# Gates multiplied into the second layer's weights in three feed-forward stages

## The chip, the cores and the metric

The kernel runs on the 8 cores of one Trainium2 chip. Each core computes 128 of the 1024 tokens (4 sequences of 32); there is no exchange between cores. The metric is the device time in microseconds of the slowest core, the median of several runs. A difference within about 0.3% can't be told from no change.

## What is computed

A chain of four blocks on x (32 sequences, 32 tokens, 128 features), conditioned by one vector per sequence: an attention block with 16 heads and a mixture of 8 experts, a gated block with two branches, a gated block with one branch, and a graph attention block. The blocks in the middle are four feed-forward stages of one form, called stage 0 to stage 3 here (stage 0 is the pair of branches, both from the same normalised input):

```python
shift, scale, gate = jnp.split(silu(t) @ ada_w + ada_b, 3, axis=1)     # one row per sequence
norm = _layernorm(x) * (1.0 + scale[:, None]) + shift[:, None]
h = gelu(norm @ w1 + b1)
x = x + gate[:, None] * (h @ w2 + b2)                                 # stage 0: masked
```

The hidden width is 256, 256, 128 and 256 in stages 0 to 3. After them comes the graph part: a mask and a bias for each token and each of 20 neighbours (from an integer adjacency input) enter the attention scores as additive offsets, in two directions, before a softmax.

## The kernel before

Every core holds its 128 tokens as the tile `x[:, 0, :]`, tokens on partitions, features along the free dimension. The program is written by hand for each engine; semaphores set the order, and each engine takes its instructions strictly in the order in which they are written. All products are float32; each product of TensorE shows as two records in the trace, and a transpose as one.

Lines 1041 to 1269 are attention and experts. Then comes the loop `for k in range(4)` that stands once in each engine's program: VectorE lines 924 to 961, ScalarE 625 to 637, TensorE 1381 to 1414. One stage runs like this:

- VectorE: statistics of x (L930, L932). ScalarE: logarithm and exponential make the reciprocal root (L629, L631). VectorE: normalisation `fxn` (L934).
- TensorE transposes `fxn` into bank 2 (L1389), then a product that only keeps the engine busy (`stay_busy`, L1034, 256 columns).
- VectorE multiplies by the scale (L938, into `gT`). In the same place it adds the gate's bias to the gate product (L940, `gates[:, k, :]`, one row per token) and copies the share of the next stage (L943).
- TensorE: first layer, one or two chunks of 128 hidden units (L1393). The shift's share has been put into the accumulator ahead (L1371). ScalarE: GELU with bias (L636). TensorE: second layer (L1400) onto the second bias, which `stage_bias` has placed in bank X as a product with the identity (L1216).
- VectorE: accumulator times gate (L957 in stage 0, L959 later), then plus x (L961).
- Between second layer and next transpose TensorE works off the preparations of the next stage: share (L1371), gate product (L1208), the share after that (L1220), `stage_bias` (L1216) and `stay_busy` (L1034).

For the graph part VectorE computes `cond` and `amask` in stage 0 (L949, L951) and `vb` in stage 1 (L953). GpSimd turns them into `aoff` with three small operations (L441, L443, L445). TensorE places `aoff` into four banks by products with the identity, `graph_offsets(r)` (L1378): bank 0 of them in stage 2, bank 1 in stage 3 ahead of the second layer, banks 2 and 3 behind it. Then it transposes x (L1418) and the graph part follows (L1418 to L1462). GpSimd does nothing else in this stretch.

## Time and profile before

| What | Value |
|---|---|
| median of 3 runs | 149.31 us (148.96 to 149.48) |
| profiled execution, time | 148.89 us |
| profiled execution, span of the slowest core (core 0) | 147.0 us |
| spans of the other cores | 144.8 to 146.2 us |
| mean granted TensorE clock, core 0 and all cores | 0.965; 0.965 to 1.000 |
| busy share of core 0: TensorE, VectorE, ScalarE, GpSimd | 90%, 77%, 68%, 28% |

The time of an execution is the span of its slowest core and some 1.9 us around it. In the views, PE is TensorE, PEld its loads of weights, DVE is VectorE, ACT ScalarE and POOL GpSimd. An arrow `<-` in a group names what is written and what is read; in brackets at the end of a line stands how long the engine was idle before it, and what ended that. The four stages fill the time from about 116 us to 135 us of the span; in that stretch the granted clock is at its full level.

### The profile page before, as it was taken

To read this page: it belongs to the slowest core of one execution; us is meant where nothing else is said; L and a number is where in the kernel's file an instruction comes from. 1 tells how busy PE (TensorE), PEld (TensorE's weight loads), DVE (VectorE), ACT (ScalarE), POOL (GpSimd) and SP (SyncE) were. 2 spreads that over 40 slices of the span, in tenths; PEclk is the share of its full clock that TensorE was granted. 3 is DMA by queue.
4 is the path that set the end of the run, shared out by engine and by line. 5 is a ranking of instruction groups with operands and counts; after the bars stand their busy time and mean duration, and the time that the engine had idled before them with its cause. 6 is when DMAs were issued, how large, how long until landed. Compare 5 with 4: busy or idle time off the path is not lost.

```text
span 147.0 us, 4820 instructions; the slowest of 8 cores (144.8 to 147.0 us)
## 1 busy us (share of the span) xinstructions
PE 132.9 (90%) x1935; PEld 94.2 (64%) x1935; DVE 113.5 (77%) x257; ACT 100.6 (68%) x211; POOL 41.2 (28%) x68
## 2 busy tenths in 40 slices
PE   7567999999999989899999999796999999989981
PEld 5344478765565557458667667765998765658751
DVE  0794369499999999999778988879997574644594
ACT  4101255959899698796894995769995487786270
POOL 1627701991516237069252320200000001000000
PEclk9955599999999999999999999999999999999999
DMA  2799997700070521602600000000000000000000
GB/s 69 193 346 322 321 347 221 265 7 9 9 276 4 179 110 21 269 4 33 259 7 0 2 4 4 0 4 0 4 4 0 2 0 0 4 0 0 4 0 18
DMA packets 4077, 12.23 MB, mean 83 GB/s; under 512 B 716, under 2 KB 1368, under 8 KB 3928
## 3 DMA queue, kind: packets, MB, share of 16 engines
q1 hardware_dynamic: 4056, 11.93, 25.1%
q8 instruction: 15, 0.25, 0.7%
q14 instruction: 6, 0.05, 0.1%
HBM read 11.86 MB, written 0.07 MB: 81 GB/s over the span
## 4 chain that ended last, share of the span: by engine, by line
PE 47%; DVE 26%; issue 11%; ACT 10%; DMA 2%; POOL 2%; SPq 0%; DVEq 0%; ACTq 0%; POOLq 0%
PE PS_ALL L1041 12%; PE PS_ALL L1055 5%; DVE cmp L792 4%; DVE qkn L709 4%; ACT kT L501 4%; DVE ss L701 4%; PE PS_ALL L1067 3%; PE PS_ALL L1034 2%; PE PS_ALL L1269 2%; DMA x<-in_x 2%; PE PS_ALL L1400 2%; PE PS_ALL L1090 2%; ACT sq L473 2%; PE PS_ALL L1234 1%; PE PS_ALL L1393 1%
## 5 line engine op out<-in xcount | busy, mean ns | idle before, releaser
L1041 PE MATMUL PS_ALL<-wqk,hT 128*128 128x512 f32 x64 | 35.5, 646 | 0.0
L709 DVE TENSOR_TENSOR qkn<-PS_ALL,rstd 128x512 f32<-128x512 f32 x32 | 21.2, 684 | 5.8 <-ACT rstd L485 5.6
L701 DVE TENSOR_REDUCE ss<-sq 128x8 f32<-128x512 f32 x32 | 21.7, 679 | 4.1 <-ACT sq L473 3.9
L473 ACT ACTIVATE sq<-PS_ALL 128x512 f32<-128x512 f32 x32 | 18.3, 594 | 6.0 <-PE PS_ALL L1041 5.7
L1055 PEld LDWEIGHTS PS_ALL<-early,qkn 128*128 128x128 f32 x128 | 14.3, 142 | 10.5 <-DVE qkn L709 5.7
L1055 PE MATMUL PS_ALL<-early,qkn 128*128 128x128 f32 x128 | 18.3, 277 | 1.5 <-ACT wout_nat L545 0.6
L501 ACT ACTIVATE kT<-PS_ALL,early 64x512 f32<-64x512 f32 x24 | 17.7, 772 | 0.1
L1041 PEld LDWEIGHTS PS_ALL<-wqk,hT 128*128 128x128 f32 x64 | 11.1, 208 | 2.9 <-issue 2.5
L493 ACT ACTIVATE qT<-PS_ALL,early 128x512 f32<-128x512 f32 x16 | 11.6, 776 | 0.2
L523 ACT ACTIVATE hid<-PS_ALL,early 128x128 f32<-128x128 f32 x32 | 8.7, 369 | 1.9 <-PE PS_ALL L1256 1.8
L375 POOL TENSOR_TENSOR smx<-smx,rden 128x512 f32<-128x512 f32 x6 | 6.3, 1048 | 13.0 <-DVE rden L750 13.0
L1067 PEld LDWEIGHTS PS_ALL<-kT,qT 128*32 128x32 f32 x512 | 7.5, 110 | 3.5 <-ACT kT L501 2.3
L1067 PE MATMUL PS_ALL<-kT,qT 128*32 128x64 f32 x512 | 8.8, 220 | 0.8 <-ACT kT L501 0.8
L512 ACT COPY aT<-PS_ALL 128x512 f32<-128x512 f32 x8 | 4.7, 592 | 6.4 <-PE PS_ALL L1090 6.3
L1269 PE MATMUL PS_ALL<-fc,hid 128*128 128x128 f32 x64 | 8.6, 279 | 0.5 <-ACT hid L523 0.5
L479 ACT ACTIVATE vpe<-ss,eps 128x16 f32<-128x16 f32 x16 | 4.9, 308 | 5.9 <-DVE ss L701 5.6
L1256 PE MATMUL PS_ALL<-gT,fc 128*128 128x128 f32 x64 | 8.7, 282 | 0.0
L365 POOL TENSOR_TENSOR sc<-smx 128x256 f32<-128x256 f32 x5 | 3.7, 731 | 18.2 <-ACT smx L507 18.2
L792 DVE TENSOR_TENSOR cmp<-wout_nat,padj 128x1024 bf16<-128x1024 f32 x7 | 8.3, 1219 | 0.0
L1269 PEld LDWEIGHTS PS_ALL<-fc,hid 128*128 128x128 f32 x64 | 7.7, 192 | 0.9 <-issue 0.7
L1256 PEld LDWEIGHTS PS_ALL<-gT,fc 128*128 128x128 f32 x64 | 7.7, 191 | 0.3 <-issue 0.3
L441 POOL TENSOR_SCALAR aoff<-amask 128x40 f32<-128x40 f32 x1 | 0.2, 225 | 25.0 <-DVE amask L951 25.0
(217 smaller groups left out, 269.0 us busy)
## 6 DMA issues: line engine op xcount, KB each, us to landing
fc<-in_fc SPq DMA_DIRECT2D x8, 512.0 KB, 4.3
mid_sb<-in_mid SPq DMA_DIRECT2D x1, 1666.0 KB, 16.0
wqk<-in_wqk SPq DMA_DIRECT2D x4, 256.0 KB, 6.4
rows_sb<-in_rows SPq DMA_DIRECT2D x1, 774.0 KB, 18.6
mid_sb<-in_ada SPq DMA_DIRECT2D x1, 512.0 KB, 7.5
wout_nat<-in_wout_nat SPq DMA_DIRECT2D x1, 512.0 KB, 9.2
wv_nat<-in_wv_nat SPq DMA_DIRECT2D x1, 512.0 KB, 10.2
wv<-in_wv SPq DMA_DIRECT2D x1, 512.0 KB, 11.4
```

Of the source, the lines that this page charges most:

```text
L473: AC(sq[:, c % 2, :], qk_bank(c), ACT.Square).then_inc(sq_done, 1)
L493: AC(qT[:, rs, :], heads_bank(g, r).rearrange("p (r t) -> p r t", r=4), ACT.Identity, scale=col("qn_g"), bias=col("qn_b")).then_inc(t_copi ...
L501: last = AC(kT[hs, rs, :, par, :], heads_bank(g, r)[hs, :].rearrange("p (r b t) -> p r b t", r=4, t=N), ACT.Identity, scale=col("kn_g")[hs ...
L523: AC(hid[:, e % NHID, c, :], hid_bank(e)[:, P * c:P * (c + 1)], ACT.Gelu_apprx_tanh, bias=col(f"b1_{e}_{c}")).then_inc(hid_done, 1)
L701: V.tensor_reduce(ss[:, 8 * c:8 * (c + 1)], sq[:, c % 2, :].rearrange("p (h d) -> p h d", d=HD), AX.X, ALU.add).then_inc(ss_done, 1)
L709: V.tensor_tensor(heads(qkn[:, cs]), heads(qk_bank(c)), over(rstd[:, 8 * c:8 * (c + 1)], 8, HD), ALU.mult).then_inc(qkn_done, 1)
L792: V.tensor_tensor(cmp[:, g, :, :], own_p[:, :, :], over(padj[:, g, :], E, P) if g else ordered[:, :, :], ALU.is_lt).then_inc(cmp_done, 1)
L1041: M(qk_bank(c), hT[:, P * g:P * (g + 1)], wqk[:, CH * c:CH * (c + 1)], start=True, stop=True).then_inc(qk_mm, 1)
L1055: last = TR(heads_bank(g, r)[:, P * j:P * (j + 1)], qkn[:, CH * r + P * j:CH * r + P * (j + 1)], ident)
L1067: last = M(S0[bs, :].rearrange("p (u r m) -> p u r m", u=2, m=N)[:, :, r, :], qT[:, r, bs], kT[:, r, b, :, :], start=True, stop=True)
L1256: last = M(hid_bank(e)[:, P * c:P * (c + 1)], fc1[:, e, P * c:P * (c + 1)], gT[:, :], start=True, stop=True)
L1269: last = M(out_of(e), hid[:, e % NHID, c, :], fc2[:, e, c, :], start=(c == 0), stop=(c == DC - 1))
```

## The change

In stages 1 to 3 the gate is no longer multiplied with the accumulator. Since every sequence has one gate row, TensorE broadcasts the four gate rows of the core's sequences over all partitions (`broadcast_gates`, in place of some of the `stay_busy` products and, in stage 0, behind the first layer). VectorE adds the gate's bias and writes `gate_rows` (128x512). GpSimd multiplies the second layer's weights by them, one copy per sequence (`gated_weights`, 128x512 per chunk), and the second bias by the gates (`gated_bias`). The second layer is then one product per chunk and sequence, with 32 columns of hidden activations as weights. Gated bias and the tokens themselves enter the same accumulator as products with the identity (`stage_bias`, now between first and second layer). The accumulator, in bank X or in bank 4 by turns (`stage_sum`), is then the new x; the next stage's statistics and normalisation read it there, and a copy into `x` is made beside them. Stage 0 keeps its multiply and add.

The sums `cond` and `amask` move from stage 0 to stage 3; `graph_offsets(1)`, in stage 3 ahead of the second layer, is now the first that waits for `aoff`, and `graph_offsets(0)` moves behind the transpose of the graph part. Some semaphores are merged, with new counts (left out below, apart from `aoff_done`).

```diff
+        gate_rows = wqk[:, 0:GB * D].rearrange("p (b d) -> p b d", d=D)
+        gated_at = {1: 4 * D, 2: 12 * D, 3: 4 * D}
+        gated = lambda k, c: wqk[:, gated_at[k] + GB * D * c:gated_at[k] + GB * D * (c + 1)].rearrange("p (b d) -> p b d", d=D)
...
+        GATE_ROWS = tb(1)
+        stage_sum = lambda k: X[:, 0:D] if k % 2 == 0 else tb(0)[:, 0:D]
...
+            def gated_weights(k):
+
+                if k == 1:
+                    pool.wait_ge(d_mid, 16)
+                    pool.wait_ge(d_rows, 16)
+                if k == 3:
+                    pool.wait_ge(f_2, 2)
+                pool.wait_ge(rows_done, k)
+                for c in range(CHUNKS[k]):
+                    PT(gated(k, c), mid(f"f2w{k}", c).unsqueeze(1).to_broadcast([P, GB, D]), gate_rows, ALU.mult).then_inc(gated_done, 1)
+
+            def gated_bias(k):
+                pool.wait_ge(gadd_done, k + 1)
+                PT(gates[:, k, :], gates[:, k, :], row(f"f2b{k}"), ALU.mult).then_inc(fbias_done, 1)
+
+            for k in range(1, 4):
+                gated_weights(k)
+                gated_bias(k)
+
             pool.wait_ge(amask_done, 1)
-            PS(aoff[:, :], amask[:, :], -NEG, NEG, ALU.mult, ALU.add).then_inc(aneg_done, 1)
+            PS(aoff[:, :], amask[:, :], -NEG, NEG, ALU.mult, ALU.add).then_inc(aoff_done, 1)
             pool.wait_ge(vb_done, 1)
-            PS(vb[:, :], vb[:, :], row("b_bias"), 0.0, ALU.add, ALU.add).then_inc(aneg_done, 1)
-            pool.wait_ge(aneg_done, 2)
+            PS(vb[:, :], vb[:, :], row("b_bias"), 0.0, ALU.add, ALU.add).then_inc(aoff_done, 1)
+            pool.wait_ge(aoff_done, 2)
             PT(aoff[:, :], aoff[:, :], vb[:, :], ALU.add).then_inc(aoff_done, 1)
...
+            def add_gate_bias(k):
+                dve.wait_ge(gate_mm, k + 1)
+                V.tensor_tensor(gates[:, k, :], GATE, row(f"gb{k}"), ALU.add).then_inc(gadd_done, 1)
+
             for k in range(4):
                 if k == 0:
                     dve.wait_ge(comb_done, WEIGHED)
+                elif k == 1:
+                    dve.wait_ge(f_res, 1)
                 else:
-                    dve.wait_ge(f_res, k)
-                V.bn_stats(fst[:, :], x[:, 0, :]).then_inc(f_stat, 1)
+                    dve.wait_ge(f_2, k)
+                V.bn_stats(fst[:, :], x[:, 0, :] if k < 2 else stage_sum(k - 1)).then_inc(f_stat, 1)
                 dve.wait_ge(f_stat, k + 1)
                 V.bn_aggr(fmv[:, :], fst[:, :]).then_inc(f_mv, 1)
+                if k > 1:
+                    V.tensor_copy(x[:, 0, :], stage_sum(k - 1)).then_inc(f_res, 1)
+                if k > 0:
+                    add_gate_bias(k)
                 dve.wait_ge(f_rstd, k + 1)
-                V.tensor_scalar(fxn[:, :], x[:, 0, :], fmv[:, 0:1], frstd[:, 0:1], ALU.subtract, ALU.mult).then_inc(f_norm, 1)
+                V.tensor_scalar(fxn[:, :], x[:, 0, :] if k < 2 else stage_sum(k - 1), fmv[:, 0:1], frstd[:, 0:1], ALU.subtract,
+                                ALU.mult).then_inc(f_norm, 1)
                 dve.wait_ge(f_t, k + 1)
                 if k == 0:
                     dve.wait_ge(scale_done, 1)
                 V.tensor_tensor(seqs(fh[:, :]), seqs(bank(2)[:, 0:P]), per_seq(scale[:, k, :]), ALU.mult).then_inc(f_h, 1)
-                dve.wait_ge(gate_mm, k + 1)
-                V.tensor_tensor(gates[:, k, :], GATE, row(f"gb{k}"), ALU.add).then_inc(gadd_done, 1)
+                if k == 0:
+                    add_gate_bias(k)
                 if k < 3:
+                    dve.wait_ge(rows_mm, k + 1)
+                    need(dve, gated_done, sum(CHUNKS[1:k + 1]))
+                    V.tensor_tensor(gate_rows, GATE_ROWS.rearrange("p (b d) -> p b d", d=D), row(f"gb{k + 1}").unsqueeze(1).to_broadcast([P, GB, D]),
+                                    ALU.add).then_inc(rows_done, 1)
                     dve.wait_ge(share_mm, k + 2)
                     V.tensor_copy(share[:, k + 1, 0:HIDDEN[k + 1]], LATER_SHARE[:, 0:HIDDEN[k + 1]]).then_inc(share_done, 1)
+                if k == 1:
+                    dve.wait_ge(adj_done, 2)
+                    V.tensor_reduce(vb[:, :], adjw[:, :].rearrange("p (k l) -> p k l", l=L), AX.X, ALU.add).then_inc(vb_done, 1)
                 if k == 3:
+                    V.tensor_reduce(cond[:, :], adjf[:, :].rearrange("p (k l) -> p k l", l=L), AX.X, ALU.add).then_inc(cond_done, 1)
+                    dve.wait_ge(cond_done, 1)
+                    V.tensor_scalar(amask[:, :], cond[:, :], 0.0, None, ALU.is_gt).then_inc(amask_done, 1)
                     dve.wait_ge(qw_mm, 1)
                     V.tensor_copy(qW[:, :], QW).then_inc(qW_done, 1)
                 if k == 0:
-                    dve.wait_ge(adj_done, 2)
-                    V.tensor_reduce(cond[:, :], adjf[:, :].rearrange("p (k l) -> p k l", l=L), AX.X, ALU.add).then_inc(cond_done, 1)
-                    dve.wait_ge(cond_done, 1)
-                    V.tensor_scalar(amask[:, :], cond[:, :], 0.0, None, ALU.is_gt).then_inc(amask_done, 1)
-                if k == 1:
-                    V.tensor_reduce(vb[:, :], adjw[:, :].rearrange("p (k l) -> p k l", l=L), AX.X, ALU.add).then_inc(vb_done, 1)
-                dve.wait_ge(f_2, k + 1)
-                dve.wait_ge(gadd_done, k + 1)
-                if k == 0:
+                    dve.wait_ge(f_2, 1)
+                    dve.wait_ge(gadd_done, 1)
                     V.scalar_tensor_tensor(ft[:, :], X[:, 0:D], maskf[:, 0:1], gates[:, k, :], ALU.mult, ALU.mult).then_inc(f_resm, 1)
-                else:
-                    V.tensor_tensor(ft[:, :], X[:, 0:D], gates[:, k, :], ALU.mult).then_inc(f_resm, 1)
-                dve.wait_ge(f_resm, k + 1)
-                V.tensor_tensor(x[:, 0, :], ft[:, :], x[:, 0, :], ALU.add).then_inc(f_res, 1)
-
-
+                    dve.wait_ge(f_resm, 1)
+                    V.tensor_tensor(x[:, 0, :], ft[:, :], x[:, 0, :], ALU.add).then_inc(f_res, 1)
+
+            dve.wait_ge(f_2, 4)
+            V.tensor_copy(x[:, 0, :], stage_sum(3)).then_inc(f_res, 1)
...
-                need(pe, f_resm, k)
-                M(X[:, 0:D], ident, row(f"f2b{k}"), start=True, stop=False)
+                if k == 0:
+                    M(X[:, 0:D], ident, row("f2b0"), start=True, stop=False)
+                else:
+                    pe.wait_ge(fbias_done, k)
+                    M(stage_sum(k), ident, gates[:, k, :], start=True, stop=False, skip_group_check=True)
+                    pe.wait_ge(f_res, k)
+                    M(stage_sum(k), ident, x[:, 0, :], start=False, stop=False, skip_group_check=True)
+
+            def broadcast_gates(k, bs):
+
+                need(pe, rows_done, k - 1)
+                for b in bs:
+                    last = M(GATE_ROWS[:, D * b:D * (b + 1)], siluT[:, b:b + 1].to_broadcast([P, P]), mid(f"gate{k}"), start=True, stop=True)
+                if bs[-1] == GB - 1:
+                    last.then_inc(rows_mm, 1)
...
-                if r == 0:
-                    pe.wait_ge(aoff_done, 1)
+                if r == 1:
+                    pe.wait_ge(aoff_done, 3)
...
-                stay_busy(bank((k + 1) % 2), 1, 2 * P)
+                if k < 3:
+                    broadcast_gates(k + 1, (0, 1) if k == 0 else (2, 3))
+                else:
+                    stay_busy(bank((k + 1) % 2), 1, 2 * P)
                 pe.wait_ge(f_h, k + 1)
                 for c in range(CHUNKS[k]):
                     M(stage_bank(k, c)[:, 0:P], mid(f"f1w{k}", c), fh[:, :], start=False, stop=True).then_inc(f_1, 1)
-                if k == 2:
-                    graph_offsets(0)
+                if k == 0:
+                    broadcast_gates(1, (2, 3))
+                else:
+                    stage_bias(k)
                 if k == 3:
+                    pe.wait_ge(rows_done, 3)
                     graph_offsets(1)
+                need(pe, gated_done, sum(CHUNKS[1:k + 1]))
                 for c in range(CHUNKS[k]):
                     pe.wait_ge(f_gelu, sum(CHUNKS[:k]) + c + 1)
-                    last = M(X[:, 0:D], fhid[:, c, :], mid(f"f2w{k}", c), start=False, stop=(c == CHUNKS[k] - 1))
+                    if k == 0:
+                        last = M(X[:, 0:D], fhid[:, c, :], mid(f"f2w{k}", c), start=False, stop=(c == CHUNKS[k] - 1))
+                    else:
+                        for b in range(GB):
+                            bs = slice(N * b, N * (b + 1))
+                            last = M(stage_sum(k)[bs, :], fhid[:, c, bs], gated(k, c)[:, b, :], start=False, stop=(c == CHUNKS[k] - 1),
+                                     skip_group_check=True)
                 last.then_inc(f_2, 1)
                 if k == 3:
                     pe.wait_ge(gadd_done, 4)
...
                     later_share(k + 2)
                 else:
                     M(QW, cond_tok[:, :, :].rearrange("p b t -> p (b t)"), mid("wsq"), start=True, stop=True).then_inc(qw_mm, 1)
-                stage_bias(k + 1)
-                stay_busy(bank(k % 2), 1, 2 * P)
+                if k < 2:
+                    broadcast_gates(k + 2, (0, 1))
+                else:
+                    stay_busy(bank(k % 2), 1, 2 * P)
             pe.wait_ge(f_res, 4)
             TR(bank(2)[:, 0:P], x[:, 0, :], ident).then_inc(vt_mm, 1)
-            stay_busy(bank(1), 1, 2 * P)
+            graph_offsets(0)
```

## Rows read from the trace of the kernel before

**Rows 1.** Chain of waits, one changeover (start us, us, what; end of stage 1)

```profile
125.02 0.41 PE PS_ALL L1371 x2
...
126.38 0.42 PE PS_ALL L1216 x2
...
126.79 0.43 PE PS_ALL L1034 x2
```

**Rows 2.** Timeline, same changeover (start us, us, engine, line, operation, shapes, count)

```profile
125.06 0.29 DVE L959 TENSOR_TENSOR ft<-PS_ALL,gates 128x128 f32<-128x128 f32 x1 [0.94 <-PE PS_ALL L1400]
...
125.71 0.29 DVE L930 BATCH_NORM_STATS2 fst<-x 128x6 f32<-128x128 f32 x1
```

**Rows 3.** Timeline, the next changeover, end of stage 2

```profile
129.47 0.29 DVE L959 TENSOR_TENSOR ft<-PS_ALL,gates 128x128 f32<-128x128 f32 x1 [1.07 <-PE PS_ALL L1400]
...
131.62 0.14 PEld L1389 LDWEIGHTS PS_ALL<-early,fxn 128*128 128x128 f32 x1 [0.66 <-DVE fxn L934]
```

**Rows 4.** Timeline, stage 3 and the step into the graph part

```profile
131.99 0.29 DVE L938 TENSOR_TENSOR gT<-PS_ALL,scale 128x128 f32<-128x128 f32 x1 [0.42 <-PE PS_ALL L1389]
...
132.93 0.62 ACT L636 ACTIVATE fhid<-PS_ALL,early 128x128 f32<-128x128 f32 x2 [0.43 <-PE PS_ALL L1393]
...
133.35 0.56 PEld L1400 LDWEIGHTS PS_ALL<-mid_sb,fhid 128*128 128x128 f32 x4
...
133.82 0.97 PEld L1378 LDWEIGHTS PS_ALL<-aoff,early 128*128 128x128 f32 x8
...
134.80 0.14 PEld L1418 LDWEIGHTS PS_ALL<-early,x 128*128 128x128 f32 x1
```

**Rows 5.** Groups by line and shape (count, busy us, mean ns, idle before)

```profile
L709 DVE TENSOR_TENSOR qkn<-PS_ALL,rstd 128x512 f32<-128x512 f32 x32 | 21.2, 684 | 5.8 <-ACT rstd L485 5.6
...
L375 POOL TENSOR_TENSOR smx<-smx,rden 128x512 f32<-128x512 f32 x6 | 6.3, 1048 | 13.0 <-DVE rden L750 13.0
...
L417 POOL TENSOR_TENSOR rows_sb<-rows_sb 128x128 f32<-128x128 f32 x1 | 0.5, 458 | 0.0
```

**Rows 6.** Timeline, stage 0 and its end

```profile
118.60 0.71 PE L1393 MATMUL PS_ALL<-gT,mid_sb 128*128 128x128 f32 x4
...
118.66 0.40 DVE L943 COPY share<-PS_ALL 4x256 f32<-4x256 f32 x1
...
120.33 0.35 DVE L957 SCALAR_TENSOR_TENSOR ft<-PS_ALL,maskf,gates 128x128 f32<-128x128 f32 x1 [0.53 <-PE PS_ALL L1400]
...
120.72 0.29 DVE L961 TENSOR_TENSOR x<-ft,x 128x128 f32<-128x128 f32 x1
...
122.15 0.35 DVE L934 TENSOR_SCALAR fxn<-x,fmv,frstd 128x128 f32<-128x128 f32 x1 [0.60 <-ACT frstd L631]
```

**Rows 7.** Timeline, preparation of the graph offsets

```profile
118.99 0.59 DVE L949 TENSOR_REDUCE cond<-adjf 128x40 f32<-128x440 f32 x1
...
119.89 0.23 POOL L441 TENSOR_SCALAR aoff<-amask 128x40 f32<-128x40 f32 x1 [25.04 <-DVE amask L951]
...
124.21 0.44 POOL L443 TENSOR_SCALAR vb<-vb,rows_sb 128x40 f32<-128x40 f32 x1 [4.10 <-DVE vb L953]
...
124.74 0.27 POOL L445 TENSOR_TENSOR aoff<-aoff,vb 128x40 f32<-128x40 f32 x1
```

**Rows 8.** Timeline, GpSimd beside VectorE during group attention

```profile
93.80 1.05 POOL L375 TENSOR_TENSOR smx<-smx,rden 128x512 f32<-128x512 f32 x1 [7.31 <-DVE rden L750]
...
94.38 0.51 DVE L776 TENSOR_TENSOR prob<-gsub,grden 128x24 f32<-128x24 f32 x1
```

**Rows 9.** Timeline, start of the kernel, VectorE and GpSimd

```profile
5.44 1.79 DVE L676 TENSOR_SCALAR xn<-x,mv,rstd 128x128 f32<-128x128 f32 x1 [0.38 <-POOL rstd L359]
...
5.35 1.80 POOL L382 MEMSET kT<- 128x2048 f32 x1
```

**Rows 10.** Timeline of TensorE, scores in 32-column tiles

```profile
85.92 1.10 PE L1067 MATMUL PS_ALL<-kT,qT 128*32 128x64 f32 x64
...
86.95 0.66 PE L1090 MATMUL PS_ALL<-early,smx 128*128 128x128 f32 x4
```

49 lines of the change are left out of this document (25 added, 24 removed).

## The prediction

> **What bounds the kernel now.** I read the page first. TensorE is busy for 90% of the span and VectorE for 77%, but these are averages over very different stages, so they don't price this change. What counts is the stretch from about 116 us to 135 us, in which four feed-forward stages of one 128x128 tile follow each other and no engine has a backlog. I read it in the chain of waits and then in the timeline, engine by engine. In the chain, the end of stage 1 belongs to TensorE: after the second layer come the share product (L1371), the gate product, the next share, the bias product (L1216, 0.42 us) and the clock filler (L1034, 0.43 us), and only then the transpose of the next stage, 2.20 us after 125.02 [rows 1]. In the timeline the VectorE path of the same changeover is just as long: gate multiply at 125.06, add, statistics at 125.71, then normalisation [rows 2]. So two paths are tied here, and taking 0.65 us (125.71 less 125.06) off one gives only what the other allows. At the end of stage 2 it is the VectorE path alone that sets the time: gate multiply at 129.47, transpose at 131.62 [rows 3].
>
> **Removed, stages 1 to 3.** Gate multiply and token add go away: 0.65 us on the VectorE path [rows 2]. The bias product leaves TensorE's queue between stages, 0.42 us [rows 1]. The filler's 256 columns in that place become two gate broadcasts of 128 columns; a product with 128 columns of weights costs TensorE 0.24 us (four of the offset products, 0.97 us) [rows 4], two 0.49 us against the filler's 0.43 us [rows 1]. End of stage 1: TensorE gives 0.42 less 0.06 us, VectorE 0.65 us; the smaller one counts, **-0.36 us**. End of stage 2: VectorE's path bounds, **-0.65 us**, with TensorE next and close behind. The statistics and the normalisation now read PSUM; I price that at nothing, as the qkn multiply that reads 128x512 from PSUM shows no penalty (684 ns for four times the columns of a 0.29 us operation) [rows 2, 5]. The copy of the tokens and the gate add (0.3 us each at most) stand in the time in which ScalarE computes the reciprocal root: VectorE waited 0.60 us for it [rows 6]. That just fits; if it doesn't, 0.1 us per stage is late. The two new accumulations of tokens and gated bias (0.49 us together) stand between first and second layer, where TensorE waits for the GELU anyway; if that cover were gone, they would cost their 0.49 us a stage.
>
> **Added in stage 0.** Two more broadcasts follow the first layer, whose two products start at 118.60 and take 0.49 us. They end at 119.58 and are readable some 0.22 us later (the busy time of that group, 0.71 us, less 0.49 us) [rows 4, 6]. VectorE then adds the gate bias over 128x512 from PSUM, 0.68 us by the qkn row [rows 5], until 120.48. The share copy comes behind it and takes 0.33 us until the next can start [rows 6, 7], so stage 0's gate multiply starts near 120.74 instead of 120.33: +0.41 us, since VectorE works in order and the second layer is done by then [rows 6].
>
> Behind it stands the token add, which reads two tensors in SBUF. GpSimd by then multiplies the weights: 128x512 with a broadcast operand took it 1.05 us [rows 5], so chunk 0 runs from 120.58 to 121.63. What happens then is in the trace: a 128x24 multiply of two SBUF tensors began at 94.38 while such a GpSimd operation ran (93.80 to 94.85) and ended at 94.89, 0.51 us, just after it [rows 8]. So the token add, which would end at 121.42, ends at 121.67, against 121.01 before: +0.66 us. The normalisation reads and writes SBUF. Such an operation (L676) took 1.79 us against 0.35 us while GpSimd's memset ran, and ended 0.08 us behind it [rows 6, 9]. It would start at 122.81. GpSimd's chunk 1 ends at 122.72 and the gated bias (0.46 us) [rows 5] at 123.18, so the normalisation ends at 123.26 against 122.50: **+0.76 us** for stage 0 in all. If neither operation were held up, only the 0.41 us would be left and the whole sum would be 0.35 us smaller: 150.2 us, one bound. The Trainium skill, SBUF — State Buffer, section "SBUF: two separate sides", calls the pair of ports that VectorE and GpSimd share an exclusive lock, held for a whole instruction, which a VectorE operation with two SBUF inputs or in a two-port mode needs. It speaks against putting this work on GpSimd; by it the sum is the one above.
>
> Later GpSimd work (stage 2's weights, 1.05 us, stage 3's, 2.1 us) lies beside VectorE operations that read PSUM, and its results are wanted more than 1 us after they are ready. In stage 1 the second layer needs both chunks at about 125.0; they are there by 122.8.
>
> **The second layer** becomes four products of 32 columns of weights per chunk. The nearest row is the scores: 64 such records of 64 moving columns in 1.03 us until the next group starts, 16 ns each [rows 10]; for 128 columns 32 ns, eight records 0.26 us per chunk, where one whole product takes 0.24 us. In stages 1 and 2 this waits for the GELU as before, so I count nothing. The other bound is no overlap at all: 4 x 0.24 = 0.97 us per chunk. I take the row of the same tile form.
>
> **Moved into stage 3.** Here lies the largest term. The graph offsets `graph_offsets(1)` stood after the first layer of stage 3 before, too, but their data were ready 7 us earlier. Now cond and amask are computed behind the scale multiply of stage 3, then GpSimd needs three operations, and TensorE waits for the third (`aoff_done` 3) in front of `graph_offsets(1)` and so of the second layer. With t as the start of the scale multiply: cond starts at t+0.2 (estimated: the multiply lasts 0.29 us and neighbours overlap a little); from cond to GpSimd's first operation it took 0.90 us; that one 0.23 us; from the second to the third 0.53 us; the third 0.27 us; the handover 0.05 us [rows 7]. Together t+2.18. Two of the offset products take half of 0.97 us, 0.49 us [rows 4], so the second layer starts at t+2.67. Before, it started at 133.35, t+1.36, as soon as the GELU was done [rows 4]: **+1.31 us**. Nothing covers it: behind the waiting instruction on TensorE stand the offset products, the second layer, the remaining offsets and the transpose that opens the graph part. The second layer itself: two chunks, 0.52 us and 0.17 us for the change of tile form, since both GELUs are long done, against 0.47 us from its start to the next load (133.82): **+0.22 us** [rows 4]. The 0.17 us is what the share product, alone in its tile form, takes above a whole one (0.41 less 0.24 us) [rows 1]. After the second layer, offsets 2 and 3 hold TensorE for 0.97 us, as before [rows 4]; VectorE's final copy (0.3 us in place of multiply and add, 0.65 us) is done well before that, so its gain of 0.35 us is **not** realised. `graph_offsets(0)` replaces a filler of like length: nothing.
>
> The other edits merge semaphores and change no order of work: nothing.
>
> **Sum:** +0.76 - 0.36 - 0.65 + 1.31 + 0.22 = **+1.28 us**. On the profiled execution: span 147.0 us to 148.3 us, time 148.89 us to 150.2 us. This execution lies 0.42 us below the median of the runs, 149.31 us; I put the difference on the median: **150.6 us**.
>
> **Rivals.**
> - *The offsets don't hold TensorE up.* If the graph offsets were ready by t+0.87 (1.36 less 0.49), the 1.31 us would vanish, and 149.3 us would remain; if the token add and the row add of stage 0 were also hidden (0.76 us), 148.5 us, **faster**. Its mechanism is VectorE and GpSimd finishing cond to aoff inside the GELU time; it decides from the point where aoff is ready at t+0.87. For it: VectorE and GpSimd are otherwise idle there. Against: five operations in series with their measured durations are longer than the GELU path [rows 4, 7]. 148.5 to 149.3 us.
> - *GpSimd keeps the ports over both chunks.* No row shows what happens when a second GpSimd operation is queued while VectorE waits. If it goes first, the token add ends only with chunk 1, 1.05 us later [rows 5]; the normalisation then starts at 123.8 and finds GpSimd idle or in the bias. Some 0.9 us more: 151.5 us.
> - *The narrow products don't overlap.* 0.7 us more for the last chunk of stages 1 and 2 each and 1.4 us in stage 3: 153.4 us. Against: the scores row [rows 10]. The Trainium skill, TensorEngine Tiling (Array Packing), "Key Properties", says that a change of tiling mode drains the engine; by it a second change counts too, behind the second layer of stage 3, and the time would be 150.8 us.
> - *The change doesn't do what it says*, so that VectorE's path is no shorter: bn_stats on PSUM waits for f_2 as the gate multiply did, so this would need a slow PSUM read, for which I see nothing; it would add 1.07 us, and I give it no chance of its own.
>
> **How the numbers follow.** Forecast (150.0 to 151.2 us) 0.60; offsets not held up 0.18, of which 0.10 is faster and 0.08 the same; both chunks 0.12; no overlap 0.05; the rest, 0.05, near no change, if several terms are each a little too large. What a measurement can tell from no change is about 0.3%, 0.45 us. Faster 0.11, same 0.12, slower 0.77. The range from 149.4 to 151.9 us takes in the bound without the lock (150.2), the second rival (151.5) and part of the small terms; below it lies the first rival, above it the third.
>
> **What would show it.** In stage 3 TensorE idle for about 0.9 us ahead of the offset products, released by GpSimd's aoff (L445 before). A token add of stage 0 longer than 0.29 us, ending with GpSimd's first weight chunk. Gate multiplies and adds gone from stages 1 to 3; from the second layer's end to the next transpose some 1.85 us at the end of stage 1 and 1.5 us at the end of stage 2. Eight records per chunk within 0.3 us. The prediction fails if the offsets' wait is shorter than 0.5 us, or if the narrow products take 0.97 us a chunk.

## The result and the profile after

| | before | after |
|---|---|---|
| median of 4 runs each | 149.39 us (148.96 to 150.72) | 152.54 us (151.87 to 153.29) |
| profiled execution, time | 148.89 us | 152.07 us |
| its span, slowest core | 147.0 us (core 0) | 150.2 us (core 4) |

The changed kernel takes 1.0196 times as long (95% interval 1.0111 to 1.0282), 3.15 us by the medians. The forecast was 150.6 us: the sign is right, but the forecast +1.28 us is less than half of the 3.15 us, and 152.54 us lies above the range. Executions in a slower state (one die over 1% longer than the other at a lower clock, or a time over 1.5% above the kernel's fastest) are left out of the ratios and medians of the experiments.

First the spans and granted clocks of the cores of the kernel after:

```profile
core 0: 147.0 us, clock 0.998
...
core 4: 150.2 us, clock 0.955
core 5: 149.2 us, clock 0.977
```

The cores differ by over 3 us, though all do the same work. Part of that lies ahead of the stages, in both kernels: the first scale multiply starts at 118.08 on core 4 and at 116.23 on core 0; before, at 118.25 on the slowest core (core 0) and at 116.05 on core 1. The rest lies in the stages, so I read every core. The measure used from here on is an **interval**: the time from one scale multiply (`gT`, L938 before, L974 after) to the next, for the last one to the transpose product that opens the graph part (L1418, L1484). All of them come from the timelines of the eight cores.

| Interval, us | before, all 8 cores | after, 6 cores at full clock | after, core 4 | after, core 5 |
|---|---|---|---|---|
| stage 0 to 1 | 4.67 | 5.85 | 5.96 | 6.00 |
| stage 1 to 2 | 4.67 | 4.27 | 5.50 | 5.23 |
| stage 2 to 3 | 4.41 | 4.01 | 4.01 | 4.01 |
| stage 3 to graph part | 2.81 | 4.48 | 4.48 | 4.48 |
| sum | 16.56 | 18.61 | 19.95 | 19.72 |

From that transpose to the start of VectorE's last operation (L1016, L1054) it is 9.96 us before (134.81 to 144.77, core 0) and 9.90 us after (134.84 to 144.74, core 0). So 2.05 - 0.06 = 2.0 us are in every core, and cores 4 and 5 lose 1.3 and 1.1 us on top. The slowest core decides, and here it is one that came late into the stages and lost the clock as well. The predicted changes of the four intervals were +0.76, -0.36, -0.65 and +1.53 us; measured are +1.18, -0.40, -0.40 and +1.67 us.

**End of stage 0.** The timeline of core 4 (VectorE, GpSimd and TensorE) answers to [rows 6]:

```profile
119.62 0.69 DVE L980 TENSOR_TENSOR wqk<-PS_ALL,rows_sb 128x512 f32<-128x512 f32 x1 [1.05 <-PE PS_ALL L1265]
120.23 0.40 DVE L983 COPY share<-PS_ALL 4x256 f32<-4x256 f32 x1
120.48 2.54 POOL L455 TENSOR_TENSOR wqk<-mid_sb,wqk 128x512 f32<-128x512 f32 x2 [25.81 <-DVE wqk L980]
120.56 0.33 DVE L996 SCALAR_TENSOR_TENSOR ft<-PS_ALL,maskf,gates 128x128 f32<-128x128 f32 x1
120.69 0.52 PEld L1422 LDWEIGHTS PS_ALL<-tokens_of,share 4*128 4x128 f32 x4 [0.76 <-DVE share L983]
...
120.92 0.97 DVE L998 TENSOR_TENSOR x<-ft,x 128x128 f32<-128x128 f32 x1
...
122.99 0.45 POOL L459 TENSOR_TENSOR gates<-gates,rows_sb 128x128 f32<-128x128 f32 x1
...
123.04 0.48 DVE L969 TENSOR_SCALAR fxn<-x,fmv,frstd 128x128 f32<-128x128 f32 x1 [0.42 <-ACT frstd L656]
123.57 0.14 PEld L1440 LDWEIGHTS PS_ALL<-early,fxn 128*128 128x128 f32 x1 [1.00 <-DVE fxn L969]
```

The token add takes 0.97 us instead of 0.29 us and ends at 121.89. Two GpSimd products take 2.54 us, so the first ends near 121.75: the add ends 0.14 us behind it, and 1.13 us ahead of the end of the second one (123.02). The normalisation takes 0.48 us and ends 0.08 us behind the gated bias (123.44), as in [rows 9]. TensorE waits 0.76 us for the share and 1.00 us for the normalised rows; before, it had no wait over 0.44 us there:

```profile
118.25 0.29 DVE L938 TENSOR_TENSOR gT<-PS_ALL,scale 128x128 f32<-128x128 f32 x1 [0.42 <-PE PS_ALL L1389]
...
122.55 0.14 PEld L1389 LDWEIGHTS PS_ALL<-early,fxn 128*128 128x128 f32 x1 [0.44 <-DVE fxn L934]
```

These waits are idle time ahead of a load of weights; ahead of the products themselves they are 0.57 and 0.81 us. The page's group gives the price of the GpSimd product, and the [rows 5] group beside it is unchanged. The third line is a group of the page before, one product of two full tensors:

```profile
L455 POOL TENSOR_TENSOR wqk<-mid_sb,wqk 128x512 f32<-128x512 f32 x5 | 6.3, 1273 | 29.8 <-DVE wqk L980 29.8
...
L381 POOL TENSOR_TENSOR smx<-smx,rden 128x512 f32<-128x512 f32 x6 | 6.3, 1047 | 13.0 <-DVE rden L775 13.0
...
L365 POOL TENSOR_TENSOR sc<-smx 128x256 f32<-128x256 f32 x5 | 3.7, 731 | 18.2 <-ACT smx L507 18.2
```

**The clock.** Time by slices of 5 us, core 4 (columns: slice, length, busy us and count of PE, PEld, DVE, ACT and POOL, granted clock, DMA share, GB/s):

```profile
120.00:125.00 5.00, 3.62 (x21) 2.85 (x20) 3.38 (x10) 2.66 (x4) 2.95 (x3) 0.87 0.02 3
125.00:130.00 5.00, 5.00 (x40) 3.74 (x39) 2.96 (x10) 3.80 (x6) 1.72 (x2) 0.79 0.00 0
130.00:135.00 5.00, 4.78 (x35) 3.41 (x35) 3.47 (x11) 3.95 (x7) 3.14 (x5) 1.00 0.00 0
```

The same for TensorE alone, in slices of 0.5 us around the transpose at 123.57 (slice, length, busy us and count, granted clock, DMA share, GB/s):

```profile
123.00:123.50 0.50, 0.00 (x0) 1.00 0.00 0
123.50:124.00 0.50, 0.43 (x2) 0.66 0.00 0
124.00:124.50 0.50, 0.50 (x5) 0.50 0.00 0
```

The clock falls at the end of the second wait, after TensorE stood idle for 0.81 us, and is back at 1.00 by 127.5; core 0 has the same waits and shows 1.00 throughout. Over the interval from stage 1 to 2 it averages 0.72 on core 4 and 0.77 on core 5, so for part of that time it was at 1.2 instead of 2.4 GHz. There is nothing like it in these stages before.

**Ends of stages 1 and 2**, timeline of core 0, which keeps its clock; they answer to [rows 2] and [rows 3]:

```profile
123.66 1.28 ACT L652 ACT_TABLE_LOAD   x1
...
124.23 0.30 DVE L961 BATCH_NORM_STATS2 fst<-PS_ALL 128x6 f32<-128x128 f32 x1 [0.31 <-PE PS_ALL L1463]
...
125.52 0.41 DVE L969 TENSOR_SCALAR fxn<-PS_ALL,fmv,frstd 128x128 f32<-128x128 f32 x1 [0.18 <-ACT frstd L656]
125.98 0.14 PEld L1440 LDWEIGHTS PS_ALL<-early,fxn 128*128 128x128 f32 x1
...
127.67 1.28 ACT L652 ACT_TABLE_LOAD   x1
...
128.28 0.30 DVE L961 BATCH_NORM_STATS2 fst<-PS_ALL 128x6 f32<-128x128 f32 x1 [0.47 <-PE PS_ALL L1463]
...
128.96 0.29 ACT L654 ACTIVATE fvpe<-fmv,eps 128x1 f32<-128x1 f32 x1
129.29 0.20 ACT L656 ACTIVATE frstd<-fvpe 128x1 f32<-128x1 f32 x1
129.31 0.29 DVE L951 TENSOR_TENSOR gates<-PS_ALL,rows_sb 128x128 f32<-128x128 f32 x1 [0.34 <-PE PS_ALL L1246]
...
129.53 0.41 DVE L969 TENSOR_SCALAR fxn<-PS_ALL,fmv,frstd 128x128 f32<-128x128 f32 x1
129.99 0.14 PEld L1440 LDWEIGHTS PS_ALL<-early,fxn 128*128 128x128 f32 x1 [0.46 <-DVE fxn L969]
```

Gate multiply and token add are gone and the statistics start at once. At the end of stage 1 TensorE reaches its transpose without a wait. But the normalisation ends at 125.93, only 0.05 us ahead of the load, which is the same handover as at the end of stage 2, where TensorE does wait. The table load held the root up here too: it ends at 124.94 and `fvpe` starts at 124.95, though the statistics were complete at 124.74 (L963). So both paths end together, and no run shows which of them decides. At the end of stage 2 it is 1.71 us from the statistics to the transpose; in the kernel before it was 1.50 us, from this line to the transpose at 131.62 in [rows 3]:

```profile
130.12 0.29 DVE L930 BATCH_NORM_STATS2 fst<-x 128x6 f32<-128x128 f32 x1
```

Two things are late together: the table load ends at 128.95 and only then `fvpe` runs, and the gate add waits 0.34 us for TensorE and stands ahead of the normalisation.

**Stage 3**, timeline of core 4, answers to [rows 4] and [rows 7]:

```profile
133.55 0.29 DVE L974 TENSOR_TENSOR gT<-PS_ALL,scale 128x128 f32<-128x128 f32 x1 [0.42 <-PE PS_ALL L1440]
133.76 0.60 DVE L988 TENSOR_REDUCE cond<-adjf 128x40 f32<-128x440 f32 x1
...
134.66 0.22 POOL L466 TENSOR_SCALAR aoff<-amask 128x40 f32<-128x40 f32 x1 [0.94 <-DVE amask L990]
...
135.51 0.27 POOL L470 TENSOR_TENSOR aoff<-aoff,vb 128x40 f32<-128x40 f32 x1
135.89 0.52 PEld L1429 LDWEIGHTS PS_ALL<-aoff,early 128*128 128x128 f32 x4 [1.03 <-issue]
135.93 0.64 PE L1429 MATMUL PS_ALL<-aoff,early 128*128 128x80 f32 x4 [0.87 <-POOL aoff L470]
136.50 0.38 PEld L1463 LDWEIGHTS PS_ALL<-wqk,fhid 128*32 128x32 f32 x16
...
137.07 0.97 PEld L1429 LDWEIGHTS PS_ALL<-aoff,early 128*128 128x128 f32 x8 [0.20 <-issue]
```

TensorE waits 0.87 us for the third GpSimd operation. With t = 133.55 the offsets start at t+2.34 (forecast t+2.18), the second layer at t+2.95 (t+2.67). The 16 narrow products take 0.57 us until the next load. Both GELUs had ended by 135.1.

### The profile page after: what moved, and what is told of

The parts are those of the page before. It is cut to its first block, busy times and chain, and to the rows that moved or that the text cites. A ratio compares the mean times of both kernels' runs of the same rounds, so it can differ in the third digit from the quotient of the medians.

```text
span 150.2 us, 4929 instructions; the slowest of 8 cores (146.7 to 150.2 us)
## 1 busy us (share of the span) xinstructions
PE 134.6 (90%) x1983; PEld 97.2 (65%) x1983; DVE 115.4 (77%) x257; ACT 100.7 (67%) x211; POOL 48.8 (32%) x76
## 4 chain that ended last, share of the span: by engine, by line
PE 45%; DVE 27%; issue 11%; ACT 9%; POOL 2%; DMA 2%; SPq 0%; DVEq 0%; POOLq 0%; ACTq 0%
PE PS_ALL L1079 12%; PE PS_ALL L1093 5%; DVE cmp L817 4%; DVE qkn L734 4%; ACT kT L526 4%; DVE ss L726 4%; PE PS_ALL L1105 3%; PE PS_ALL L1320 2%; PE PS_ALL L1265 2%; DMA x<-in_x 2%; PE PS_ALL L1128 2%; ACT sq L498 2%; PE PS_ALL L1285 1%; PE PS_ALL L1429 1%; PE PS_ALL L1447 1%
## 5 line engine op out<-in xcount | busy, mean ns | idle before, releaser
L455 POOL TENSOR_TENSOR wqk<-mid_sb,wqk 128x512 f32<-128x512 f32 x5 | 6.3, 1273 | 29.8 <-DVE wqk L980 29.8
```

## The experiments

The line numbers in the fences are those of each kernel. Where an experiment has one timed execution, its conclusion rests on the intervals, which repeat from core to core within 0.02 us at full clock.

### The kernel after once more (s0)

No edit.

> The changed kernel unedited, for a narrower ratio and for the spread over cores. Between the starts of the scale multiplies of stages 0, 1, 2 and 3 and the transpose that opens the graph part, cores at full clock took 5.85, 4.27, 4.01 and 4.48 us after the change (before: 4.67, 4.67, 4.41, 2.81), a sum of +2.05 us. Theory (fixed delays alone): every core shows these four intervals again and the time is about 1.4% above before. Rival (a clock drop on top, seen on 2 of 8 cores in stage 1): at least one core again has a stage 1 longer than 5 us with a granted clock below 0.8 in it, and the time is 1.8 to 2.3% above before.

Measured: 151.24 us against 148.69 us before, ratio 1.0167 (1.0112 to 1.0222). That lies between the 1.4% of the theory and the 1.8% of the rival; the trace decides for the rival. Six cores have the intervals of the table within 0.01 us. Now cores 4 and 6 lose the clock: 6.00 us, then 5.25 and 5.31 us, at a mean clock of 0.77 and 0.75. The fixed part repeats; the drop takes now these cores, now those. Of the 2.55 us, 2.0 us are the fixed part.

### The offsets early again (s1)

```diff
@@ GpSimd, behind gated_bias(2), out of the place behind stage 3
+                if k == 2:
+                    pool.wait_ge(amask_done, 1)
+                    PS(aoff[:, :], amask[:, :], -NEG, NEG, ALU.mult, ALU.add).then_inc(aoff_done, 1)
...
@@ VectorE: cond and amask behind stage 0's gate add, out of stage 3
+                    V.tensor_reduce(cond[:, :], adjf[:, :].rearrange("p (k l) -> p k l", l=L), AX.X, ALU.add).then_inc(cond_done, 1)
```

> cond and amask back in stage 0, where VectorE stands idle for about 1.05 us before the gate rows, and GpSimd's three aoff operations between the gated bias of stage 2 and the weights of stage 3. Theory (TensorE waits in stage 3 for aoff, 1.03 us in the trace): the interval from stage 3's scale multiply to the graph transpose falls from 4.48 to 3.4 to 3.5 us, the other three stay within 0.1 us. Rival (the second layer of stage 3 is late because of its weights or the tile change): less than 0.3 us is gained.

Measured: the last interval is 3.37 us on every core instead of 4.48 us, -1.11 us, just below the 3.4 us expected; the others are as in the kernel after. One execution took 150.73 us, with the clock lower on cores 0, 1 and 7 (5.52, 5.51 and 5.20 us from stage 1 to 2). In the timeline (TensorE's products, core 1) the offsets now follow the tokens' product at once:

```profile
134.43 0.39 PE L1261 MATMUL PS_ALL<-x,early 128*128 128x128 f32 x2
134.66 0.57 PE L1431 MATMUL PS_ALL<-aoff,early 128*128 128x80 f32 x4
135.16 0.65 PE L1465 MATMUL PS_ALL<-wqk,fhid 128*32 128x128 f32 x16
```

The wait for `aoff` was 1.11 us of stage 3's price. What is left, 0.56 us over 2.81 us, is the two offset products ahead of the second layer, where gated bias and tokens have taken the GELU's time, and the narrow products.

### Stage 0's sum in PSUM (s2)

```diff
+        ft0, x1 = X[:, D:2 * D], X[:, 2 * D:3 * D]
+        stage_in = lambda k: x[:, 0, :] if k == 0 else x1 if k == 1 else stage_sum(k - 1)
...
-                    V.scalar_tensor_tensor(ft[:, :], X[:, 0:D], maskf[:, 0:1], gates[:, k, :], ALU.mult, ALU.mult).then_inc(f_resm, 1)
+                    V.scalar_tensor_tensor(ft0, X[:, 0:D], maskf[:, 0:1], gates[:, k, :], ALU.mult, ALU.mult).then_inc(f_resm, 1)
                     dve.wait_ge(f_resm, 1)
-                    V.tensor_tensor(x[:, 0, :], ft[:, :], x[:, 0, :], ALU.add).then_inc(f_res, 1)
+                    V.tensor_tensor(x1, ft0, x[:, 0, :], ALU.add).then_inc(f_resm, 1)
```

> Stage 0's gate multiply and token add write to PSUM, and stage 1 reads there, so that token add and normalisation each have at most one SBUF tensor as input and GpSimd's weights run on beside them. Theory (both operations wait for the ports that GpSimd holds): the token add falls from 0.97 to 0.3 us, stage 1's normalisation from 0.48 to 0.41 us, and the interval from stage 0 to stage 1 from 5.85 to 5.0 to 5.2 us. Rival (the token add is long for another reason, such as its own semaphore): both stay as they are, 5.85 us.

Measured: 149.33 us in one execution; first interval 5.13 us on all cores, -0.72 us. Timeline, core 0:

```profile
119.63 2.49 POOL L457 TENSOR_TENSOR wqk<-mid_sb,wqk 128x512 f32<-128x512 f32 x2 [25.81 <-DVE wqk L982]
...
120.08 0.30 DVE L1000 TENSOR_TENSOR PS_ALL<-PS_ALL,x 128x128 f32<-128x128 f32 x1
...
121.53 0.41 DVE L971 TENSOR_SCALAR fxn<-PS_ALL,fmv,frstd 128x128 f32<-128x128 f32 x1 [0.23 <-ACT frstd L658]
122.00 0.14 PEld L1442 LDWEIGHTS PS_ALL<-early,fxn 128*128 128x128 f32 x1 [0.27 <-DVE fxn L971]
```

Same sums, same GpSimd work beside them: with one operand and the result in PSUM the add is not held up (0.30 us). The Trainium skill, SBUF — State Buffer, section "Who interferes with whom", says that a VectorE instruction with two SBUF inputs contends with a GpSimd instruction that reads SBUF and one with at most one such input, outside the two-port modes, does not; 0.97 and 0.30 us agree. 5.13 us is also, within 0.01 us, the bound without the lock of the prediction (4.67 + 0.41) plus 0.06 us, by which the normalisation from PSUM is longer (0.41 for 0.35 us).

### Fillers at the end of stage 0 (s3)

```diff
                     broadcast_gates(k + 2, (0, 1))
+                    if k == 0:
+                        stay_busy(bank(0), 2, 2 * P)
```

> Two more filler products of 256 columns (0.43 us each) in the idle time of TensorE at the end of stage 0, about 1 us before stage 1's transpose. Theory (the idle time is what precedes the clock drop that some cores show in stage 1): no core has a granted clock under 0.95 in stage 1, the intervals stay 5.85 and 4.27 us on all cores, and the time is 0.5 to 1.0 us below that of the unedited changed kernel in this call. Rival (the drop has nothing to do with that idle time): some cores still show a stage 1 of more than 5 us and the time is the same within 0.3 us.

Measured: 150.31 us (149.94 to 151.04), ratio to before 1.0108 (1.0065 to 1.0152), and by the medians 0.93 us below s0 on the same chip (the intervals of the two ratios overlap). All eight cores of its profile keep a clock of 1.00 in the stages, and their intervals are 5.86, 4.27, 4.01 and 4.48 us: nothing is gained at full clock, only the drop is gone. The spans of all executions say the same: in seven of the nine of the unedited kernel (the first four and s0) the slowest core took 149.4 us or more, in none of the six here more than 149.2 us. The products fill the hole ahead of the transpose (TensorE, core 4):

```profile
120.65 0.71 PE L1265 MATMUL PS_ALL<-mid_sb,siluT 128*128 128x128 f32 x4
121.20 1.03 PE L1072 MATMUL PS_ALL<-fc,early 128*128 128x256 f32 x4
122.17 0.33 PE L1440 MATMUL PS_ALL<-early,fxn 128*128 128x128 f32 x1
```

### The idle time alone, in the kernel before (s10)

```diff
                 if k == 0:
+                    for n in range(2):
+                        V.tensor_reduce(vb[:, :], adjf[:, :].rearrange("p (k l) -> p k l", l=L), AX.X, ALU.add).then_inc(cond_done, 1)
+                        dve.wait_ge(cond_done, n + 2)
                     V.scalar_tensor_tensor(ft[:, :], X[:, 0:D], maskf[:, 0:1], gates[:, k, :], ALU.mult, ALU.mult).then_inc(f_resm, 1)
```

> The kernel before with two more reductions of 128x440 on VectorE (0.59 us each) in front of stage 0's gate multiply, which only keep TensorE waiting for about 1.2 us more at the end of stage 0; no folding, no weights on GpSimd. Theory (it is TensorE's idle time there that brings the lower clock): the interval from stage 0 to 1 is 5.8 to 6.0 us, and some cores show a granted clock under 0.95 in stage 0 or 1 with a stage 1 of more than 5 us; the time is 1.2 us above before and up to 1 us more for the clock. Rival (the drop comes from the changed kernel's own work, such as the broadcast products or GpSimd's multiplies): all cores keep the full clock in the stages and stage 1 stays at 4.67 us.

Measured: 150.64 us (149.46 to 150.91), ratio 1.0125 (1.0052 to 1.0198). Six cores: 5.95, 4.66, 4.41 and 2.81 us. Cores 2 and 5: 6.10 us, then 5.08 and 5.53 us, at a mean clock of 0.88 and 0.75. TensorE's products on core 0 show the idle time, which is the same on all six cores at full clock:

```profile
120.84 0.49 PE L1219 MATMUL PS_ALL<-rows_sb,early 128*128 128x128 f32 x2 [0.37 <-DVE ft L960]
121.16 0.60 PE L1037 MATMUL PS_ALL<-fc,early 128*128 128x256 f32 x2
122.66 0.33 PE L1392 MATMUL PS_ALL<-early,fxn 128*128 128x128 f32 x1 [0.90 <-DVE fxn L934]
```

No gate is folded here, no narrow product, no weights on GpSimd. So idle time of TensorE at this place is enough to bring the drop to some cores. On core 5 the clock falls in the second wait, on core 2 already behind the first (0.37 us), 1.6 us ahead of the transpose. With s3 the cause is tested from both sides, with one profile each; the trace adds the moment: on all 11 cores of the changed kernel that lost the clock in the profiles (counted below), it fell between 0.6 us ahead of the transpose that ends the second wait and 0.1 us behind it.

### ScalarE's tables, the gate add, and both (s4, s8, s9)

s4 leaves out the table load ahead of stage 3's root; s8 puts the gate add of stages 2 and 3 behind the normalisation; s9 has both edits.

```diff
-                nc.scalar.preload_act_table_set("natural_log_exp_and_others")
+                if k < 3:
+                    nc.scalar.preload_act_table_set("natural_log_exp_and_others")
...
-                if k > 0:
+                if k == 1:
                     add_gate_bias(k)
                 dve.wait_ge(f_rstd, k + 1)
...
+                if k > 1:
+                    add_gate_bias(k)
                 dve.wait_ge(f_t, k + 1)
```

> In stage 3 ScalarE's logarithm and exponential are replaced by Identity and the table load ahead of them is left out, so stage 3 is normalised wrongly; nothing else changes. Theory (after the GELU of stage 2 the table load of 1.28 us ends only at 132.14 in the trace, later than the statistics, and holds the logarithm up by 0.14 us): the interval from stage 2 to stage 3 falls from 4.01 to 3.85 to 3.90 us on every core. Rival (the statistics from PSUM are slow, or TensorE bounds): it stays at 4.01 us.

> In stages 2 and 3 the gate add (gate product plus bias) moves from ahead of the normalisation to behind it. In the changed kernel's trace, at the end of stage 2, it waited 0.34 us for TensorE's gate product and started at 129.31 on core 0, while the root was ready at 129.49; the normalisation started at 129.53. Theory (two bounds of equal length: the root behind ScalarE's table load, and the gate add in VectorE's queue): moving the gate add alone leaves the interval from stage 2 to 3 at 3.95 to 4.01 us. Rival (the gate add alone bounds): it falls to 3.8 us. The interval from stage 1 to 2, which TensorE's queue sets, stays at 4.27 us for both.

> As the kernel before it in this call, and also without the table load and with Identity in place of logarithm and exponential in stage 3, so that stage's normalisation is wrong. Theory (two equal bounds): only with both gone does the interval from stage 2 to 3 fall, from 4.01 to 3.80 to 3.87 us. Rival (neither is a bound; TensorE's queue or PSUM reads are): it stays at 3.97 us or more.

| | interval stage 2 to 3 |
|---|---|
| after | 4.01 us |
| s4, no table load | 3.99 to 4.00 us |
| s8, gate add later | 4.00 to 4.01 us |
| s9, both | 3.87 or 3.88 us, all cores |

My theory for s4, that the table load alone bounds, fell: in its timeline the gate add still waits 0.34 us for TensorE's product. s8 alone moves nothing either, as the root then comes last. Only both together bring 0.14 us. Two paths are tied. The single times (149.97, 150.84 and 151.01 us) say little here: none of the cores of s4 lost the clock in the stages, one did in s8 and one in s9.

### A second layer of whole products (s7)

```diff
-                        for b in range(GB):
-                            bs = slice(N * b, N * (b + 1))
-                            last = M(stage_sum(k)[bs, :], fhid[:, c, bs], gated(k, c)[:, b, :], start=False, stop=(c == CHUNKS[k] - 1),
-                                     skip_group_check=True)
+                        last = M(stage_sum(k), fhid[:, c, :], gated(k, c)[:, 0, :], start=False, stop=(c == CHUNKS[k] - 1),
+                                 skip_group_check=True)
```

> The changed kernel with one whole product per chunk in the second layer of stages 1 to 3, all sequences with the gates of sequence 0, so the values are wrong; weights, waits and the rest as they are. Theory (narrow products overlap four at a time, 0.26 us per chunk against 0.24, and a change of tile form costs about 0.1 to 0.2 us): the intervals of stages 1, 2 and 3 fall by less than 0.2 us each. Rival (narrow products run one by one): they fall by 0.7, 0.7 and 1.4 us.

Measured: 5.85, 4.27, 4.03 and 4.19 us; 152.44 us in one execution, with the clock lower on cores 6 and 7. So four narrow products per chunk cost nothing in stages 1 and 2 and 0.29 us in stage 3, where less than 0.2 us was expected. In the trace of s7 the offset products take 0.45 us to the next load and the second layer 0.44 us; in the kernel after it is 0.61 and 0.57 us. So 0.16 us lie ahead of the narrow products and 0.13 us in them. They overlap: no such 0.7 us per chunk as in the third rival. The Trainium skill, TensorEngine Tiling (Array Packing), "Key Properties", lets the engine drain at a change of tiling mode; with one change (0.17 us) the prediction had 0.22 us, with two it would be 0.39 us, and 0.29 us lies between them.

### The offset products moved in the kernel before (s6)

```diff
-                stay_busy(bank((k + 1) % 2), 1, 2 * P)
+                if k < 3:
+                    stay_busy(bank((k + 1) % 2), 1, 2 * P)
+                else:
+                    graph_offsets(1)
...
-            stay_busy(bank(1), 1, 2 * P)
+            graph_offsets(3)
```

> The kernel before with the offset placements of banks 1 and 3 moved to filler places, without any folding. Theory (its last changeover is bound by gate multiply and token add on VectorE, 0.67 us, as much as by the offsets): the interval from stage 3 to the graph transpose stays at 2.7 to 2.81 us, and the others are unchanged. Rival (the offsets alone were the bound): it falls to 2.5 us, and the combined kernel owes its last interval to the placements rather than to folding.

Measured: 148.02 us in one execution, with intervals of 4.66, 4.66, 4.41 and 2.81 us: unchanged. So the offset products don't set the end of stage 3 there. What does is by reading of the trace VectorE's gate multiply and add ahead of the graph's transpose; no run took these away alone.

### All of it put together (s5)

The kernel after with the edits of s1 and s2, the share copied ahead of the gate rows, and the offset products spread over the places of fillers:

```diff
                 if k < 3:
+                    dve.wait_ge(share_mm, k + 2)
+                    V.tensor_copy(share[:, k + 1, 0:HIDDEN[k + 1]], LATER_SHARE[:, 0:HIDDEN[k + 1]]).then_inc(share_done, 1)
                     dve.wait_ge(rows_mm, k + 1)
...
-                    stay_busy(bank((k + 1) % 2), 1, 2 * P)
+                    pe.wait_ge(rows_done, 3)
+                    graph_offsets(1)
...
                     graph_offsets(2)
-                    graph_offsets(3)
                     break
...
-            stay_busy(bank(1), 1, 2 * P)
+            graph_offsets(3)
```

> The stage 0 sum in PSUM, the offsets' data early, the share copy ahead of the gate rows, and the four offset placements in places where fillers or the final copy stand anyway: bank 1 behind stage 3's transpose, bank 2 behind the second layer, bank 0 behind the graph transpose, bank 3 in place of the filler before the graph's keys. Theory (the terms add up): intervals of 4.8 to 5.0, 4.27, 4.01 and 2.5 to 2.6 us, 0.7 to 1.0 us less than the kernel before on every core, no core with a granted clock under 0.95 in the stages, ratio 0.993 to 0.996. Rival (the folding costs as much elsewhere as it gives, or the offset placements show up later): the ratio is 1.000 or above.

Measured: **147.52 us** (146.92 to 148.09, 8 runs) against 148.62 us of the kernel before, ratio **0.9933 (0.9908 to 0.9958)**, so it is faster than the kernel before by 0.7%. Intervals: 4.81 or 4.82, 4.27, 4.01 and 2.52 or 2.53 us, 15.62 us in sum against 16.56 us before, clock 1.00 on all cores in the stages. Its timeline (core 7, the slowest) shows stage 3 without a hole ahead of offsets and second layer:

```profile
130.06 0.33 PE L1444 MATMUL PS_ALL<-early,fxn 128*128 128x128 f32 x1
...
130.22 0.58 PE L1433 MATMUL PS_ALL<-aoff,early 128*128 128x80 f32 x4
...
131.87 0.64 PE L1465 MATMUL PS_ALL<-wqk,fhid 128*32 128x128 f32 x16
```

The last interval is 0.29 us shorter than before, where s6 gained nothing: folding does bring its 0.3 us to stage 3 as soon as nothing else is in the way.

## Why the prediction was wrong in its size

The step that failed outright is a term that the sum lacks: what TensorE's clock does behind the longer wait, about 1 us on the slowest core. The other 0.7 us are terms of the wrong size: stage 0 (0.42 us too little), the end of stage 2 (0.25 us too much gain) and stage 3 (0.14 us too little), against 0.1 us in the other direction (0.04 us at the end of stage 1, 0.06 us in the graph part).

- **End of stage 1, -0.36 us:** measured -0.40 us. TensorE's queue gives that, as forecast, but VectorE's path gives no more: its statistics start 0.64 us earlier (2.79 us behind the scale multiply before, 2.15 us after), and from there to the transpose it takes 1.75 us in place of 1.51 us, 0.18 us of it for the table load and 0.06 us for the normalisation. The 0.65 us that the prediction gave this path was not there; that the size came right hid it.
- **End of stage 2, -0.65 us: too much.** Measured is -0.40 us. The step named TensorE as next and did not look at ScalarE: its table load ends at 128.95 and the root cannot start earlier. Nor did it see that the gate add, priced at nothing because it fits into the root's time, waits itself for a product. s9 gives 0.14 us back, and the normalisation from PSUM, priced at nothing, costs 0.06 us (0.41 for 0.35 us). -0.40 - 0.14 - 0.06 = -0.60 us; the statistics start 0.60 us earlier than before, not 0.65 us. From the second layer's end to the transpose it is 1.84 us at the end of stage 1 (forecast 1.85 us) and 1.77 us here (forecast 1.5 us).
- **Stage 0, +0.76 us: too little.** Measured is +1.18 us. The order of VectorE's queue was right: the gate multiply starts 2.08 us behind the scale multiply before (118.25 to 120.33), and 2.48 us after, +0.40 us (forecast +0.41). The sum as it is written gives 120.81 rather than 120.74, +0.48 us; the 0.07 us are the overlap of the gate rows with the copy behind them (0.69 us long, 0.61 us from start to start), which it does not name. The lock was right too (s2). Wrong was the length of the GpSimd product, 1.05 us from a row whose second operand repeats one value over 32 columns. The operand that repeats here (`mid`) repeats whole rows of 128 columns, and the product takes 1.27 us. That is the price of two full tensors: such products stood in the page of the kernel before with 0.46 us for 128 columns and 0.73 us for 256, which carried on in a line gives 1.28 us for 512 (an estimate). With the later end of the product and a handover of 0.14 us in place of 0.04 us, the add ends 1.05 us late, not 0.66 us; the normalisation loses 0.13 us, not 0.10 us.
- **Stage 3, +1.53 us:** measured +1.67 us. Place and cause hold; of the sizes two errors partly cancel. The second layer starts 1.59 us later than before (t+2.95 against t+1.36), not 1.31 us: the offsets are there 0.16 us later than forecast, and the two offset products take 0.61 us to the next load, not 0.49 us. From its start to the next load the second layer takes 0.57 us against 0.47 us, +0.10 us and not +0.22 us. s1 takes back 1.11 us of the 1.59 us, as the products ahead of the second layer cost their time even without the wait; s7 puts the whole price of the narrow form at 0.29 us.
- **The missing term: TensorE's clock, about 1 us.** The sum of the errors so far is 2.0 - 1.28 = 0.7 us; the rest of the 3.15 us, 1.1 us, is put down to the slowest core's drop to the lower clock in stage 1 (1.3 and 1.1 us on cores 4 and 5 of the profile). By other times it is less: 0.5 us in s0 (2.55 less 2.0 us), 0.93 us between s0 and s3, as the core that loses the clock is not always the one that comes last into the stages. The prediction took the clock as given. It priced how late VectorE makes TensorE and not what TensorE's idle time does afterwards, though its own sum made that wait longer (0.44 us before the transpose in the kernel before, 1.00 us after) and took the bias product out of that place.
- **Rivals.** Offsets not held up: false (0.87 us of wait). Both chunks under one lock: false, since the add ended 1.1 us before the second product did. Narrow products without overlap: false. This one, with 153.4 us, lay nearest to the measured time (0.9 us), and 151.5 us of both chunks was next (1.0 us); both were wrong in their mechanism. That the change does not do what it says: false, multiplies and adds are gone (its 1.07 us should be 1.01 us by the sum, 0.36 + 0.65 us).

What stays open: stage 3 of the kernel after has a like hole (0.87 us ahead of the offsets), and no core lost its clock behind it in any profile. Nor did a run show what picks the cores. In the seven profiles that keep stage 0 as the change has it and add no filler there (after, s0, s1, s4, s7, s8 and s9), 11 of 56 cores lost the clock there; in s2, s3 and s5 none of 24. In s4, one of the seven, no core did, so one profile without a drop proves little by itself. s2 alone, with one profile, doesn't prove that the lock's removal is enough for the clock.

## What to carry to other kernels

Before work goes to GpSimd, list the VectorE operations that will run beside it and have both inputs in SBUF; give them an operand and the result in PSUM (as s2 did), and price the GpSimd operation from a row with the same kinds of operands. When an edit makes TensorE wait, or takes out work that kept it busy, count the wait and then ask what a lower clock costs behind it on the slowest core. Where a path is shortened, name two next ones, table loads of ScalarE included: here 0.65 us became 0.40 us.

## What the runs showed of the hardware that was not expected

- The lower clock cost 1.1 to 1.3 us of the stages (cores 4 and 5) after TensorE had waited twice at the end of stage 0, 0.57 us (0.76 us for weight loads) and 0.81 us (1.00 us), on up to three of eight cores; in s10 one core lost it behind a wait of 0.37 us. With two filler products of 256 columns in the second wait (s3) no core of the profile lost it, and no interval grew by more than 0.01 us. The Trainium skill, TensorE: Matmul & The Clock Gate, section "What's actually happening", has a gate that passes all or half of the clock's pulses, by how busy the engine has been recently. The trace agrees as to the two levels: behind the fall the slices of core 4 read 0.50, and 1.00 before it and from 127.5 on.
- VectorE's token add behind a GpSimd product: 0.97 us for 0.29 us, ending 0.14 us after the product, and 1.13 us ahead of the end of a second one that stood right behind it. So it waited for one product and not for both.
- Sixteen products of 32 columns of weights and 128 moving columns: 0.57 us from load to load, 36 ns each. The estimate from [rows 10] was 32 ns.
- A 128x128 normalisation: 0.41 us from PSUM, 0.35 us from SBUF; a multiply of 128x512 from PSUM showed no such thing in [rows 5].
